# Two homes for split coordinates and a new order of transfers in a sampling layer; a context stage with DFT products between its projections

### Which function is being tuned?

```python
# L1: sampling
offsets = conv3x3(x, W) + b                      # 32 -> 64 channels
coords  = offsets.reshape(bc, h * w, 2) + grid
c0, c1  = clip(coords[..., 0], 0, 31), clip(coords[..., 1], 0, 31)
mapped  = bilinear(flat, c0, c1)                 # from the four neighbours
# L2: focal modulation, up to the context
y = x @ Wf + bf; q, ctx, gates = split(y)
for l, k in enumerate((k0, k1, k2)):             # 3x3, 5x5, 7x7, by channel
    ctx = gelu(dwconv_same(ctx, k))
    ctx_all = ctx_all + ctx * gates[..., l:l + 1]
ctx_all = ctx_all + gelu(mean(ctx)) * gates[..., 3:]
# L3, computed early: transforms of two kernels
A, B = fft2(pad(A)), fft2(pad(B))
mag = sqrt(Ar ** 2 + Ai ** 2 + 1e-8)
A = A * 0.95 * sigmoid(mag) / (mag + 1e-8)
```

### What does the change do?

In layer 1 group 1 gets its own home for the split terms, in a part of `prod` that the products need only from step 4 on; groups 0, 2 and 3 share the old tile. `high(g)` now waits only for the terms of the group two before. The stored images have a semaphore for each group, and their stores and loads are separate and in another order on GpSimd's queue. On SyncE's queue `coordinates(1)` goes behind the rows of steps 2 and 3, and `row_coordinates(2)` ahead of them. VectorE ends group 2's split before `clip_pair(1)`; the hooks inside `convolve(3)` stand after taps 4, 5, 7 and 8.

In layer 2 the DFT matmuls go in pairs behind each projection, and the magnitudes are worked out between them. The band loads and all loads behind them wait for the first projection. The matmuls of the global mean stand behind both halves of the last convolution, and VectorE's products and additions are in another order. The keep-warm loop has 10 turns in place of 6.

```diff
@@ -494,6 +494,8 @@
         s_loaded, LOADS = const["later_loaded"], const["later_count"]
         split = sb("split", [P, TERMS, 2, Q, HALF], BF16)
         rest = sb("rest", [P, 2, Q, HALF])
+        spare = prod[:, 1, 0:2].rearrange("p q i n -> p (q i n)")[:, 0:TERMS * Q * HALF].bitcast(BF16)
+        split = [split, spare.rearrange("p (t k q m) -> p t k q m", t=TERMS, k=2, q=Q), split, split]
...
+        xt_stored = [sem(f"xt_stored{g}") for g in range(G)]
...
             rows(1)
             row_coordinates(1)
             split_coordinates(1)
-            coordinates(1)
-            sp.wait_ge(s["xt_stored"], 16 * PR * G)
+            row_coordinates(2)
+            sp.wait_ge(xt_stored[G - 2], 16 * PR)
+            sp.wait_ge(xt_stored[G - 1], 16 * PR)
             rows(2)
             rows(3)
-            for g in range(2, G):
-                row_coordinates(g)
-                if g == 2:
-                    split_coordinates(g)
+            coordinates(1)
+            split_coordinates(2)
+            row_coordinates(3)
             for n in range(RING, TOTAL):
                 rows(n)
...
-            def transposed(g):
+            def store_transposed(g):
 
                 pool.wait_ge(s["xt_copied"], 2 * g + 2)
                 for part in range(PR):
                     nc.gpsimd.dma_start(images[g, :, :, part].rearrange("r w n -> w r n"),
-                                 xt[W * part:W * part + W, g % 2].rearrange("p r h c -> p r (h c)")).then_inc(s["xt_stored"], 16)
-                pool.wait_ge(s["xt_stored"], 16 * PR * (g + 1))
+                                 xt[W * part:W * part + W, g % 2].rearrange("p r h c -> p r (h c)")).then_inc(xt_stored[g], 16)
+
+            def load_transposed(g):
+
+                pool.wait_ge(xt_stored[g], 16 * PR)
                 nc.gpsimd.dma_start(xw[:, g].rearrange("p h q c -> p (h q c)"), images[g].rearrange("r w t n -> (r w) (t n)"))\
                   .then_inc(xw_loaded[g], 16)
 
-            transposed(0)
-            transposed(1)
+            store_transposed(0)
+            load_transposed(0)
+            store_transposed(1)
             split_rows(0)
-            transposed(2)
-            transposed(3)
+            store_transposed(2)
+            store_transposed(3)
+            load_transposed(1)
             differences(0)
             split_rows(1)
+            load_transposed(2)
+            load_transposed(3)
...
-                    hooks = {4: lambda: spread_pair(0), 5: lambda: spread_singles(0), 6: lambda: spread_pair(1),
-                             7: lambda: spread_singles(1)}
+                    hooks = {4: lambda: spread_pair(0), 5: lambda: spread_singles(0), 7: lambda: spread_pair(1),
+                             8: lambda: spread_singles(1)}
...
+                    if tap == TAPS - 1:
+                        mm.then_inc(s["conv_done"], 1)
                     if tap in hooks:
                         hooks[tap]()
-                mm.then_inc(s["conv_done"], 1)
...
             def high(g):
 
                 act.wait_ge(s["clipped"], g + 1)
-                if g > 0:
-                    act.wait_ge(terms_stored[g - 1], 16 * QUARTERS)
-                    act.wait_ge(row_terms_stored[g - 1], 16 * QUARTERS)
-                act.copy(split[:, 0], co[:, g % 2]).then_inc(s["rounded"], 1)
+                if g >= 2:
+                    act.wait_ge(terms_stored[2 * (g - 2)], 16 * QUARTERS)
+                    act.wait_ge(row_terms_stored[2 * (g - 2)], 16 * QUARTERS)
+                act.copy(split[g][:, 0], co[:, g % 2]).then_inc(s["rounded"], 1)
 
             def middle(g):
 
                 act.wait_ge(s["left"], 2 * g + 1)
-                act.copy(split[:, 1], rest[:]).then_inc(s["rounded"], 1)
+                act.copy(split[g][:, 1], rest[:]).then_inc(s["rounded"], 1)
...
             high(1)
             middle(1)
             high(2)
+            middle(2)
             half_clip(0)
-            middle(2)
             half_clip(1)
             act.wait_ge(s_loaded, LOADS)
-            act.wait_ge(s["xt_stored"], 16 * PR * G)
+            act.wait_ge(xt_stored[G - 2], 16 * PR)
+            act.wait_ge(xt_stored[G - 1], 16 * PR)
             clip_row(0)
             shift(0)
...
             dve.wait_ge(s_loaded, LOADS)
-            for g in range(2):
+            for g in range(G - 1):
                 evacuate(g)
                 clip(g)
                 take_rest(g)
+                if g == 2:
+                    clip_pair(0)
                 take_low(g)
-            evacuate(2)
-            clip(2)
-            clip_pair(0)
-            take_rest(2)
             clip_pair(1)
-            take_low(2)
             evacuate(3)
             clip_pair(2)
             clip(3)
             tail = {3: lambda: take_rest(3), 5: lambda: take_low(3)}
             for n in range(TOTAL):
+                if n == Q:
+                    dve.wait_ge(terms_stored[1], 16 * QUARTERS)
+                    dve.wait_ge(row_terms_stored[1], 16 * QUARTERS)
...
     def _(sp):
         sp.dma_start(dft, early["w"]["dft"]).then_inc(early["tables_loaded"], 16)
         sp.dma_start(early["kern"][:], early["w"]["kern"]).then_inc(early["tables_loaded"], 16)
+        sp.wait_ge(s["ctx0_done"], NJ)
         for l in range(FOCAL):
             sp.dma_start(bands[l][:], w[f"band{l}"]).then_inc(band_loaded[l], 16)
...
         pe.wait_ge(const["later_loaded"], const["later_count"])
-        project(0)
-        pe.wait_ge(early["tables_loaded"], 16 * 2)
-        for n in range(8):
-            kernel, part, half = n // 4, n // 2 % 2, n % 2
-            if n >= 2:
-                pe.wait_ge(s["ab_copied"], n - 1)
-            pe.matmul(psum[:, 6 + n % 2, :], early["kern"][:, kernel, :], dft[:, part, half * BANK:(half + 1) * BANK],
-                      start=True, stop=True).then_inc(s["ab_done"], 1)
-        for g in range(1, G):
+        for g in range(G):
             project(g)
+            if g == 0:
+                pe.wait_ge(early["tables_loaded"], 16 * 2)
+            else:
+                pe.wait_ge(s["ab_copied"], 2 * g)
+            for half in range(NH):
+                pe.matmul(psum[:, 6 + half, :], early["kern"][:, g // 2, :],
+                          dft[:, g % 2, half * BANK:(half + 1) * BANK], start=True, stop=True).then_inc(s["ab_done"], 1)
         pe.wait_ge(s["ctx0_read"], NJ * G)
         pe.wait_ge(s["ctx0_ready"], NJ * G)
         pe.wait_ge(s["q_read"], NH * G)
@@ -1114,12 +1126,12 @@
             pe.wait_ge(band_loaded[l], 16)
             for half in range(HALVES):
                 convolve(l, half)
-                if l == FOCAL - 1:
-                    pe.wait_ge(s["hsum_done"], half + 1)
-                    pe.matmul(psum[:, Q * half, 0:Q * B], const["blocks"][:],
-                              hsum[:, half].rearrange("p b c -> p (b c)"),
-                              start=True, stop=True).then_inc(s["total_done"], 1)
-        keep_warm(pe, psum[:, 1, :], const, 6)
+        for half in range(HALVES):
+            pe.wait_ge(s["hsum_done"], half + 1)
+            pe.matmul(psum[:, Q * half, 0:Q * B], const["blocks"][:],
+                      hsum[:, half].rearrange("p b c -> p (b c)"),
+                      start=True, stop=True).then_inc(s["total_done"], 1)
+        keep_warm(pe, psum[:, 1, :], const, 10)
...
-        copy_q(0)
-        for n in range(8):
+        def copy_ab(n):
+
             act.wait_ge(s["ab_done"], n + 1)
             act.copy(ab[:, n // 4, n // 2 % 2, n % 2 * BANK:(n % 2 + 1) * BANK], psum[:, 6 + n % 2, :])\
                .then_inc(s["ab_copied"], 1)
-        act.wait_ge(s["ab_copied"], 4)
-        for part in range(2):
-            act.activation(mag[:, part, :], ab[:, 0, part, :], ACT.Square).then_inc(s["mag_step"], 1)
-        for g in range(1, G):
+
+        def squares():
+
+            for part in range(2):
+                act.activation(mag[:, part, :], ab[:, 0, part, :], ACT.Square).then_inc(s["mag_step"], 1)
+
+        for g in range(G):
             copy_q(g)
-        act.wait_ge(s["scale_step"], 1)
-        act.activation(mag[:, 2, :], mag[:, 2, :], ACT.Sqrt, bias=const["eps_mag"][:]).then_inc(s["mag_step"], 1)
-        act.wait_ge(s["mag_step"], 3)
-        act.activation(mag[:, 3, :], mag[:, 2, :], ACT.Sigmoid).then_inc(s["mag_step"], 1)
+            copy_ab(2 * g)
+            copy_ab(2 * g + 1)
+            if g == 1:
+                act.wait_ge(s["ab_copied"], 4)
+                squares()
+            if g == 2:
+                act.wait_ge(s["scale_step"], 1)
+                act.activation(mag[:, 2, :], mag[:, 2, :], ACT.Sqrt, bias=const["eps_mag"][:]).then_inc(s["mag_step"], 1)
+                act.wait_ge(s["mag_step"], 3)
+                act.activation(mag[:, 3, :], mag[:, 2, :], ACT.Sigmoid).then_inc(s["mag_step"], 1)
         for l in range(FOCAL - 1):
             for half in range(HALVES):
                 gelu(l, half)
         act.wait_ge(s["a_scaled"], 2)
```

(43 more changed lines are left out.)

### Where does the old version spend its time?

One profiled execution on the slowest core, in us unless ns is written; L12 is line 12 of the kernel. 1 busy time (PEld: TensorE's weight loads), 2 busy tenths in 40 slices (PEclk: granted clock), 3 DMA queues, 4 the chain that ended last, 5 costly groups with the idle time before them and its releaser, 6 DMA issues. The chain is left out here.

```text
span 782.9 us, 19690 instructions
## 1 busy us (share of the span) xinstructions
PE 602.9 (77%) x8864; PEld 276.2 (35%) x8864; DVE 557.9 (71%) x456; ACT 376.6 (48%) x379; POOL 261.1 (33%) x152
## 2 busy tenths in 40 slices
PE   5568667986677898998989974879468859965696
PEld 4445455653111221212122112457264354422342
DVE  5787783654588988998899884229872563769885
ACT  0455544131376887887888850343211403784001
POOL 1133303152786887778777740000020000000000
PEclk9698997998789999999999998899879988996899
DMA  5000000079787999999988834100505160000302
GB/s 188 2 2 2 3 3 3 3 203 256 187 247 176 222 217 222 226 217 221 228 213 204 206 80 168 49 4 4 109 0 107 36 181 0 1 0 0 108 0 108
DMA packets 28916, 86.21 MB, mean 110 GB/s; under 512 B 7723, under 2 KB 11398, under 8 KB 28479
## 3 DMA queue, kind: packets, MB, share of 16 engines
q1 hardware_dynamic: 26338, 78.94, 40.1%
q0 software_dynamic: 2112, 4.98, 2.2%
q10 hardware_dynamic: 384, 1.05, 0.7%
HBM read 66.34 MB, written 12.32 MB: 100 GB/s over the span
## 5 line engine op out<-in xcount | busy, mean ns | idle before, releaser
L654 POOL TENSOR_SCALAR l_ramp<-l_ramp 128x1024 f32<-128x1024 f32 x64 | 178.9, 2797 | 65.4 <-ACT l_ramp L818 65.4
L915 DVE SCALAR_TENSOR_TENSOR l_prod<-l_ramp,psum 128x2048 f32<-128x2048 f32 x64 | 146.3, 2287 | 25.9 <-PE psum L745 14.2
L831 ACT ACTIVATE l_ramp<-l_ramp,l_shift 128x1536 f32<-128x1536 f32 x64 | 100.3, 1567 | 0.0
L745 PE MATMUL psum<-l_ramp,l_xs 32*32 32x512 f32 x2048 | 76.1, 615 | 31.3 <-DVE l_prod L915 25.9
L907 DVE TENSOR_SCALAR l_ramp<-psum 128x1024 f32<-128x1024 f32 x64 | 78.0, 1219 | 9.7 <-PE psum L716 9.6
L818 ACT ACTIVATE l_ramp<-psum 128x1024 f32<-128x1024 f32 x64 | 65.6, 1025 | 37.3 <-PE psum L724 37.3
L756 PE MATMUL psum<-l_prod,l_rsum 128*32 128x512 f32 x512 | 67.9, 607 | 1.5 <-DVE l_prod L915 1.5
L696 PE MATMUL psum<-l_prod,l_wc 32*32 32x512 f32 x1152 | 44.2, 654 | 9.0 <-DVE l_prod L881 8.0
L1601 PE MATMUL psum<-l_xn,l_wg 128*128 128x512 f32 x96 | 43.7, 619 | 6.8 <-DVE l_xn L1731 6.8
L132 POOL TENSOR_TENSOR l_qs<-l_qs,l_qrec 128x2048 f32<-128x2048 f32 x8 | 29.0, 3642 | 58.2 <-DVE l_qrec L384 58.2
L825 ACT ACTIVATE l_ramp<-psum 128x512 f32<-128x512 f32 x64 | 38.2, 597 | 19.8 <-PE psum L732 19.8
(11 more groups left out here) (236 smaller groups left out, 1030.2 us busy)
## 6 DMA issues: line engine op xcount, KB each, us to landing
l_ramp<-l_rows SPq DMA_DIRECT2D x256, 192.0 KB, 4.5
l_c<-l_terms SPq DMA_DIRECT2D x8, 480.0 KB, 6.5
l_terms<-l_split SPq DMA_DIRECT2D x16, 192.0 KB, 6.6
x<-in_x_dram SPq DMA_DIRECT2D x4, 512.0 KB, 5.1
l_images<-l_ramp POOLq DMA_DIRECT2D x16, 128.0 KB, 3.6
l_rows<-l_prod SPq DMA_DIRECT2D x16, 128.0 KB, 6.3
l_xw<-l_images POOLq DMA_DIRECT2D x4, 512.0 KB, 6.0
l2a_moved<-l2a_xn SPq DMA_DIRECT2D x16, 128.0 KB, 2.4
```

Of the source, the lines that this page charges most:

```text
L654: nc.gpsimd.tensor_scalar(both, both, 1.0, None, ALU.min).then_inc(s["clipped_singles"], 1)
L745: mm = pe.matmul(sums_ps[C * j:C * j + C, i, :], xs[C * i:C * i + C, g % 2, q, Q * sel + j, :], ramp1[C * i:C * i + C, n % (AHEAD + 1), j, ...
L831: act.activation(rows, rows, ACT.Relu, bias=shift0[:, 0:1]).then_inc(s["shifted0"], 1)
L915: dve.scalar_tensor_tensor(prod[:, n // Q % 2, n % Q].rearrange("p i n -> p (i n)"), ramp0[:, n % RING, :], 1.0, sums_ps.rearrange("p i n ...
```

### How long did it take before?

| what | us |
|---|---|
| time, median of 3 | 785.4 (784.64 to 786.95) |
| the profiled execution, its own time | 785.04 |
| its span | 782.9 |
| front of layer 1, first matmul to first `sums` | 145.5 to 213.8 |
| loop of 64 steps, to the last product | 213.8 to 468.1 |
| context stage of layer 2, first DVE instruction to last addition | 478.7 to 581.5 |

### Did it help?

Change in run time: -1.4%.

The changed kernel took 773.78 us (median of 4 runs, 769.23 to 775.55), against 785.02 us before (median of 4, 784.15 to 786.95) on the same chip: ratio 0.9861, 95% interval 0.9828 to 0.9895, so 10.9 us less (8.2 to 13.5). The profiled execution has a span of 770.4 us (before 782.9).

A forecast was written before the change was run, and what follows sets the result against it. The prediction took the loop to be bound by VectorE (225.75 of 254 us busy) and its handovers. Its sum was 785.4 - 11 - 4 = 770.4, with 1.5 us back: 772 us, range 765 to 780.

The forecast's parts named there:

- The wait of `high(2)` goes, and group 3's evacuation comes 9 to 12 us earlier, say 11.: Front of layer 1: the 18.84 us wait is removed, moving the evacuation from 211.3 to 199 to 202; 11 us gained.
- The loop shifts as a block.: Layer 1's 64 steps: bound by VectorE and its handovers, not by when they begin, so the front's gain is kept.
- Layer 2 gives 4 us, and VectorE carries its end.: Layer 2: VectorE gains 5.92 us before the first product and 2.6 of small waits, gets about 4.5 new; 4 us.
- nothing: Layer 2's projections: band loads delayed from the first, with its 4.44 us stall, probably stall the second as much; no gain.
- 1.5 us back for a colder clock and late rows.: Loss of 1.5 us for a colder clock after longer idle time at the stage's end and for rows landing late.

### Why was the prediction right, and which of its steps were not?

**The main cause of the outcome.** The kernel took 773.78 us in place of 785.02 (ratio 0.9861, 0.9828 to 0.9895). In the traces layer 1 gives 6.2 us of it (6.76 up to the first `sums` matmul, the first of the 64 sampling steps, less 0.60 in the loop of these steps) and layer 2 gives 3.6 us. Layer 1's gain comes from two parts of the change together. The first is a second home for the split terms (the coordinates of a group as three bf16 parts), so that `high(2)`, ScalarE's rounding of group 2's coordinates, no longer waits 18.84 us for stored terms. The second is GpSimd's new order, in which GpSimd no longer stands for the last stored image (12.73 us in the trace of before) ahead of the differences and of group 1's row terms. These two parts alone measured 0.9948 (0.9913 to 0.9982), and the loop's last product came 6.1 us earlier, as with the full change; layer 1's whole change alone measured 0.9939 (0.9905 to 0.9973). The home alone measured 1.0031 (1.0003 to 1.0059), and all the rest of the change without the home 0.9998 (0.9967 to 1.0029). GpSimd's order alone was not run, nor was layer 2's change, whose share is a difference.

This is the row of the kernel before that shows GpSimd's wait, and the row of its late transfer (timeline):

```profile
194.21 0.56 POOL L637 DMA_DIRECT2D l_xw<-l_images  x1 [12.73 <-DMA l_images<-l_ramp]
...
198.66 2.28 POOL L626 DMA_DIRECT2D l_terms<-l_split  x4
```

**"The wait of `high(2)` goes, and group 3's evacuation comes 9 to 12 us earlier, say 11."** The wait went, and the gain up to the first `sums` was 6.76 us, not 11. The term was mis-sized because the forecast let `convolve(3)`, TensorE's convolution of group 3, run its 10 us from 184.6. Counted from layer 1's first convolution it did start 2.6 us sooner than before (forecast 3.8). But TensorE stopped three times in `convolve(2)` and `convolve(3)` without a wait in its stream (releaser "issue"), 5.82 us in all against 0.89 us in the trace of before. Behind the longest stop, 4.06 us, its granted clock was 0.64, and the next 70 matmuls took 67 ns each, where the 90 ahead of the stop had 37 at a clock of 1.00. The step also named the wait alone: with the second home alone, which ends that wait as well, the front shrank by 7.7 us and the program gained nothing. The forecast never looked at GpSimd's stream.

**"The loop shifts as a block."** Right for the change: 252.57 us against 251.97. It is not a property of the loop's start, though. With the second home alone the lead at the first `sums` was 7.70 us and at the fourth product 0.71, because ScalarE waited 5.39 us for group 2's terms there. Behind the fourth product the rest of the loop took 234.6 to 237.4 us in all eight traces (last product less fourth product), whatever the front had done.

**"Layer 2 gives 4 us, and VectorE carries its end."** Right: 3.62 us in the two traces. Over the four traces with the old layer 2 the stage took 101.99 us in the mean, over the four with the new one 98.71, so 3.3 us; but single ones lie 4.7 us apart with the same code. That spread goes with TensorE's granted clock in the 20 us that begin 45 us after layer 2's first instruction, when the depthwise convolutions run. Where it was 1.00 the stage took 100.47 and 99.89 us with the old code, 96.85 and 96.66 with the new; where it was 0.83 to 0.89, 103.00 and 104.60 with the old, 100.21 and 101.12 with the new. At like clocks the new code is 3.4 and 3.1 us shorter. Why the clock fell in four of the eight is not shown. The stretch in two traces with the old layer 2, layer 1's change alone and then home and GpSimd's order alone (PE busy and its count first, the granted clock third from the end):

```profile
517.90:537.90 20.00, 20.00 (x650) 14.68 (x637) 14.85 (x7) 8.10 (x5) 0.00 (x0) 1.00 0.02 4
515.10:535.10 20.00, 19.06 (x580) 13.72 (x582) 11.34 (x8) 8.50 (x6) 0.00 (x0) 0.83 0.02 4
```

The timed ratios (0.9939 for layer 1's change alone, 0.9861 for all) put layer 2 at 0.78%, some 6 us, but with their intervals anywhere from 2.3 to 9.9 us, which the traces' 3.3 us fits. Within the stage, the first projection's stop fell from 4.44 to 1.85 us when the band loads moved, and the second's rose from 2.24 to 4.22, which is the "nothing" that was forecast; the DFT pairs between the projections left the first depthwise convolution 0.26 us earlier.

**"1.5 us back for a colder clock and late rows."** Measured: 0.21 us behind the stage and 0.60 us in the loop. No run separates the two causes that were named.

**The sum.** Forecast 11 + 4 - 1.5 = 13.5 us. The changed stages and what follows show 6.76 - 0.60 + 0.26 + 3.36 - 0.21 = 9.57 us in the traces; the times show 10.9 us, 8.2 to 13.5. The front's term was 4.2 us too large and the term for what comes back 0.7 us too large. That 772 us lay within 2 us of the measured 773.78 is in part luck: the traces fall 3.9 us short of the forecast, the times only 2.6, and no run shows where the other 1.3 us come from.

**What TensorE's stops are, and what stays open.** In the trace of before TensorE stops once in these convolutions (0.89 us), with the second home alone never. In the six kernels with GpSimd's new order it stops three times, always behind the same matmuls, 128 (with their weight loads, 256 instructions) and 127 apart, and the stops sum to 3.6 to 5.8 us. The traces have packets of 16 KB of the kind "instruction" on queue q8, and in all 19 of these stops TensorE went on 1.3 to 1.6 us after such a packet had landed. In the changed kernel the packet of the longest stop (186.22 to 190.27 us) began at 187.75 us and landed at 188.83; this is the packet in the DMA view of 187.7 to 187.9 us:

```profile
q8 instruction: 1, 0.02, 33.7%
```

With the second home alone the three packets landed at 171.26, 174.99 and 182.65 us, and TensorE ran through. So TensorE waited for instructions. The Trainium skill ("Runtime: NRT & Kernel Launch", "Instruction fetch mechanics") has the instructions of an engine fetched in blocks of 256 over its own DMA queue and the fetch mostly hidden. The spacing and the packets agree with that; that it is hidden does not hold here, with up to 5.31 us in one stop.

Why the packets came late in the front stays open. Taking transfers away shortened the longest stop from 4.06 us to 2.36 (1 MB of image loads moved to a later step) and to 2.69 (one of three broadcast rows loaded for steps 0 to 2), but neither lowered the ratio of times below the full change's. With the second home alone the DMA share was 1.01 while `convolve(3)` ran (181.0 to 188.1 us), and nothing stopped. So full transfer engines are not enough by themselves; that they lengthen the stops is likely and, for the front, not shown.

### What carries over to other kernels?

A wait that is removed pays only if the next one in line was already due: list for each engine's stream what it stands for in the same stretch, GpSimd's and the DMA queues too, before pricing the longest wait. A lead at the start of a steady loop is counted only after the last hook of the front has run (here the fourth product), not at the first step. To judge 1% with such executions, compare stretches from a common milestone, and at like granted clocks: traces of the same code differed by up to 4.5 us ahead of the change (141.0 to 145.5 us) and by 4.7 us in layer 2's stage, there with the clock.

### What did the runs show of the hardware?

- TensorE stopped for 0.2 to 5.3 us with no wait in its stream, at the same three places of its stream, 128 and 127 matmuls apart, in six kernels, and went on 1.3 to 1.6 us after a 16 KB packet of the kind "instruction" had landed. In the changed kernel the DMA share was 0.95 from 165 to 185 us and 1.02 from 185 to 204 us. With the second home alone it was 0.94 from 165 to 185 us, and 288 matmuls ran there in 10.01 us without a stop (0.86 in just these 10.01 us).
- Band loads under a projection went with a longer stop in it. Under the first one (four kernels) its stop was 3.77 to 4.48 us and the second's 1.56 to 2.24; under the second (four kernels) its stop was 4.20 to 4.51 us and the first's 1.85 to 2.04.
- Layer 2's stage took 3.6 us longer with the old code and 3.9 us longer with the new where the granted clock in 20 us of its depthwise convolutions was 0.83 to 0.89 and not 1.00.
- Runs of one kernel lie up to 10 us apart (770.09 to 780.45 us in ten runs of the one with thinner broadcast rows). The mean granted clock of the eight profiled executions goes from 0.907 to 0.925; the highest belongs to the shortest span (769.7 us), the second lowest, 0.913, to two of 776.9 and 777.9 us.
